# Four weight checks moved from VectorE to ScalarE, and FFN preparation work moved to other steps

### Which function is being tuned?

```python
x = x + attn(layernorm(x))        # x (4, 1024, 512), 16 heads of 32, blocks of 64
#   q, k, v, u = x @ W_qkvu.T;  q, k = silu(q), silu(k)
#   o = (q*q_decay) @ kv + ((q @ k.T) * diag_decay) @ v;  kv = block_decay*kv + (k*k_decay).T @ v
#   o = u * rmsnorm(o);  return o @ W_out.T
h = layernorm(x)
g = (h @ gate_w.T) * gate_s       # gate_w, up_w (1408, 512)
u = (h @ up_w.T) * up_s
x = x + ((silu(g) * u) @ down_w.T) * down_s
```

### What was edited?

The looks of gate0, up0, gate1 and up1 are made by ACT: the low, read as 32-bit integers (two float16 values each), goes through the absolute value, and the sum lands where DVE's maximum landed. They have a semaphore of their own. The squares of down0 and down2 go from steps 4 and 7 to steps 0 and 3, the highs of gate2 and up2 from 0 and 2 to 2 and 3, the low and look of down0 from step 17 to step 15.

```diff
-FFN_SQUARES = {4: ("down0",), 7: ("down2",), 8: ("down1",)}
-FFN_HIGHS = {0: ("gate2",), 2: ("up2",), 13: ("down0",), 15: ("down1",), 17: ("down2",)}
+FFN_SQUARES = {0: ("down0",), 3: ("down2",), 8: ("down1",)}
+FFN_HIGHS = {2: ("gate2",), 3: ("up2",), 13: ("down0",), 15: ("down1",), 17: ("down2",)}
-FFN_LOOKS = {1: ("up1",), 7: ("gate2",), 9: ("up2",), 17: ("down0",)}
+FFN_LOWS = {1: ("up1",), 7: ("gate2",), 9: ("up2",), 15: ("down0",)}
+ACT_LOOKS = ("gate0", "up0", "gate1", "up1")
+ACT_LOOKS_AT = {0: "gate1", 3: "up1"}
...
 # TensorE, look(i)
-                te.wait_ge(looked, sum(len(ps) for ps, _ in LOOKS[:i + 1]))
+                seen = [p for ps, _ in LOOKS[:i + 1] for p in ps]
+                if pieces[0] in ACT_LOOKS:
+                    te.wait_ge(act_looked, sum(p in ACT_LOOKS for p in seen))
+                else:
+                    te.wait_ge(looked, sum(p not in ACT_LOOKS for p in seen))
...
 # ACT
+            def look(p):
+                i = next(i for i, (ps, _) in enumerate(LOOKS) if p in ps)
+                n = LOOKS[i][0].index(p)
+                act.wait_ge(*low_done(p))
+                if ACT_LOOKS.index(p):
+                    act.wait_ge(act_looked, ACT_LOOKS.index(p))
+                nc.scalar.activation(junk[:], flat[p][1].bitcast(I32), ACT.Abs, accum_out=low_max[:, i, n:n + 1]).then_inc(act_looked, 1)
...
             square("gu1", ["gate1"])
+            look("gate0")
             for c in range(NT):
                 if c + 2 < NT:
                     u_out(c + 1)
+                if c == 1:
+                    look("up0")
...
             # FFN step k, behind its Silu
+                if k in ACT_LOOKS_AT:
+                    look(ACT_LOOKS_AT[k])
...
 # DVE
             p_low(0, 0)
-            look("gate0")
...
                     low("up0")
-                    look("up0")
...
             low("gate1")
-            look("gate1")
...
-                for piece in FFN_LOOKS.get(k, ()):
+                for piece in FFN_LOWS.get(k, ()):
                     low(piece)
-                    look(piece)
+                    if piece not in ACT_LOOKS:
+                        look(piece)
```

More of the change, by code:

```diff
@@ L263, in build_program @@
         w_hi, w_lo, k0_low = sem("w_hi"), sem("w_lo"), sem("k0_low")
-        looked = sem("looked")
+        looked, act_looked = sem("looked"), sem("act_looked")
+        junk = ctx.enter_context(nc.sbuf_tensor("junk", [P, PIECE // 2], BF16))
         chain, pool_chain = sem("chain"), sem("pool_chain")
```

### What does the profiler show before the change?

One profiled execution on the slowest core, in us unless ns is written; L12 is line 12 of the kernel. 1 busy time (PEld: TensorE's weight loads), 2 busy tenths in 40 slices (PEclk: granted clock), 3 DMA queues, 4 the chain that ended last, 5 costly groups with the idle time before them and its releaser, 6 DMA issues.

```text
span 203.4 us, 3718 instructions; the slowest of 8 cores (200.0 to 203.4 us)
## 1 busy us (share of the span) xinstructions
PE 177.2 (87%) x1352; PEld 118.3 (58%) x1352; DVE 158.5 (78%) x364; ACT 129.7 (64%) x253; POOL 53.4 (26%) x65
## 2 busy tenths in 40 slices
PE   7956998997999999998689989668999869869992
PEld 7932544663444546785575548526889748626551
DVE  2679689969952699999999989999596836996055
ACT  3979594976997939878569564642995498500000
POOL 1033040899005427736688500000000000000000
PEclk9999999999999999999969999996999979999998
DMA  4899405004247587920801095306000000000004
GB/s 111 274 306 345 177 35 206 3 0 148 77 190 185 125 206 157 334 81 3 286 30 52 0 213 185 123 3 208 3 0 3 3 3 0 3 3 3 0 35 175
DMA packets 8582, 21.83 MB, mean 107 GB/s; under 512 B 1008, under 2 KB 4336, under 8 KB 7408
## 3 DMA queue, kind: packets, MB, share of 16 engines
q1 hardware_dynamic: 8416, 21.50, 34.4%
q10 hardware_dynamic: 144, 0.02, 0.1%
HBM read 17.32 MB, written 1.05 MB: 90 GB/s over the span
## 4 chain that ended last, share of the span: by engine, by line
DVE 41%; PE 24%; ACT 15%; issue 10%; POOL 5%; DMA 4%; SPq 0%; POOLq 0%; DVEq 0%; ACTq 0%
PE main L467 6%; DVE kvq_up L1070 6%; PE main L560 4%; PE main L712 4%; DMA raw<-w_k 4%; PE sc_ps L712 3%; DVE kd_region L1311 3%; PE sc_ps L560 3%; ACT kvq_up L746 2%; DVE low_max L1093 2%; DVE att_h L1303 2%; DVE att_h L1136 2%; ACT stacks L746 2%; POOL rms L1442 2%; DVE att_h L1131 2%
## 5 line engine op out<-in xcount | busy, mean ns | idle before, releaser
L467 PE MATMUL main<-xto_region,kvq_up 128*128 128x512 f16 x84 | 18.4, 379 | 0.0
L560 PE MATMUL main<-pre_v,gate_region 128*128 128x256 f16 x88 | 14.8, 295 | 3.6 <-issue 2.9
L729 ACT ACTIVATE att_h<-kd_region 128x256 f16<-128x256 f32 x22 | 9.0, 411 | 10.1 <-DVE kd_region L1311 9.7
L560 PE MATMUL main<-pre_v,kvq_up 128*128 128x256 f16 x88 | 14.8, 296 | 0.0
L1361 POOL TENSOR_TENSOR tmp<-kd_region,tmp 128x512 f16<-128x512 f32 x7 | 10.8, 1544 | 13.9 <-DVE xb L1023 8.1
L467 PEld LDWEIGHTS main<-xto_region,kvq_up 128*128 128x128 f16 x84 | 8.2, 99 | 9.4
L560 PE MATMUL sc_ps<-pre_v,gate_region 128*128 128x256 f16 x88 | 13.4, 276 | 0.0
L1070 DVE SCALAR_TENSOR_TENSOR kvq_up<-raw,w_scale,kvq_up 128x2048 f16<-128x2048 f32 (+2 forms) x7 | 11.6, 1682 | 2.2 <-ACT kvq_up L729 2.2
L560 PE MATMUL sc_ps<-pre_v,kvq_up 128*128 128x256 f16 x88 | 13.2, 273 | 0.0
L560 PEld LDWEIGHTS main<-pre_v,gate_region 128*128 128x128 f16 x88 | 8.7, 105 | 6.8 <-issue 3.8
L712 PE MATMUL main<-stacks,att_h 128*128 128x512 f16 x44 | 10.0, 379 | 2.9 <-DVE att_h L1303 2.9
(11 more groups left out here) (225 smaller groups left out, 453.6 us busy)
## 6 DMA issues: line engine op xcount, KB each, us to landing
raw<-w_gate SPq DMA_DIRECT2D x2, 1024.0 KB, 6.6
raw<-w_up SPq DMA_DIRECT2D x2, 1024.0 KB, 7.1
stacks<-tmp SPq DMA_DIRECT2D x12, 128.0 KB, 2.3
stacks<-gate_region SPq DMA_DIRECT2D x12, 128.0 KB, 2.3
xa<-x_pre SPq DMA_DIRECT2D x2, 512.0 KB, 7.0
raw<-w_v SPq DMA_DIRECT2D x2, 512.0 KB, 10.3
xb<-x_own SPq DMA_DIRECT2D x1, 1024.0 KB, 13.2
raw<-w_q SPq DMA_DIRECT2D x1, 1024.0 KB, 16.3
```

What stands on the lines that cost most here:

```text
L467: last = nc.tensor.matmul(ps[:], weight(m, s, c)[:, g * P:(g + 1) * P], a[w][:, c, :], start=(c == 0 and n == 0), stop=(c == DC - 1 and n ...
L560: last = nc.tensor.matmul(ps[:, i * HALF:(i + 1) * HALF], weight(m, w, c)[:, cc * P:(cc + 1) * P], x2t[part][:, cc, tok], start=(part == 0 ...
L729: copy = lambda dst, src, **k: nc.scalar.activation(dst, src, ACT.Copy, **k)
```

### How long did it take before?

| | us |
|---|---|
| median of 3 runs | 206.65 (206.56 to 207.11) |
| the profiled execution | 205.17 |
| its span on the slowest core | 203.4 |
| TensorE busy (PE) | 177.2 (87%) |
| DVE busy | 158.5 (78%) |
| ACT busy | 129.7 (64%) |
| GpSimd busy (POOL) | 53.4 (26%) |
| share of the chain that ended last | DVE 41%, PE 24%, ACT 15%, issue 10% |

### What happened to the run time?

The edit saved 1.1% of the run time.

The changed kernel takes 204.92 us (median) against 206.75 us in the same comparison: ratio 0.9887, 95% interval 0.9839 to 0.9935. Repeated later beside other kernels it had a ratio of 0.9858 (0.9757 to 0.9960). The forecast of 202.8 us had the direction; it counted 3.9 us of gain where about 2.3 us came by the ratio (the medians are 1.8 us apart).

A forecast was written before the change was run, and what follows sets the result against it. From 83 us to the down projection it took VectorE, alternating with TensorE in the FFN steps, as the bound; gains of 1.1 + 1.3 + 1.0 + 0.5 = 3.9 us gave 202.8 us, range 199.8 to 206.2.

The forecast's parts named there:

- The loop: Attention loop: up0's look on ScalarE takes back about half of the 2.4 us saved on VectorE; 1.1 us gained.
- Up to step 4: FFN steps before 4: VectorE reaches gated(3) and up1's low about 1.2 us sooner, up1's look stays on path; 1.3 us.
- At step 16: TensorE's 2.52 us branch wait: ScalarE freed of squares in steps 4 and 7, VectorE decides sooner; 1.0 us gained.
- Ahead of the down projection: TensorE's 2.95 us wait there: low of down0 starts two steps earlier, VectorE decides sooner; 0.5 us gained.
- The other side: ScalarE's looks, squares or highs delay decayed scores or a Silu, down0's low precedes the branch; about 207.5 us; slower 0.09.

### Why was the prediction right in its direction and too large?

The main cause of the gain: the looks of gate1 and up1 no longer stand on VectorE between the attention loop and the branch of FFN step 4. With these two alone moved to ScalarE the kernel had a ratio to before of 0.9890 (0.9784 to 0.9995), and step 4 began 52.36 us after the loop's first query-state product, as a mean over the cores; with the whole change it was 52.27 us, before it 54.28 us. With only the two attention looks moved it stayed at 54.20 us and the ratio was 1.0049 (0.9996 to 1.0101). The moves of squares, highs and lows between the FFN steps gave nothing that shows: the two looks without any of them and the whole change ran side by side with mean spans of 200.02 and 200.03 us.

**The sum, 3.9 us, was 1.1 for the loop, 1.3 up to step 4, 1.0 at step 16 and 0.5 ahead of the down projection.** The runs show about 0.1 us (what step 4 gained with the attention looks alone), 1.9 us (with the other two looks alone), none, and at most 0.2 us.

**The loop (1.1 us foreseen, 0.1 us measured).** This is the first step that failed. It let the path run through VectorE here, and took the time saved on VectorE, 2.4 us less what ScalarE's own look delays, for time of the path. Before the change the path left VectorE in the third chunk on five of the 8 cores: for 11 us it ran over GpSimd's low of the decayed scores and its two computations of the gating factors. Of the chain that ended last, before (start, us, engine, what is written, line):

```profile
100.99 2.62 POOL att_h L1361
...
107.41 0.28 POOL rms L1438
...
112.30 0.33 POOLq L145
```

With the change no core's chain passes there, but two looks fewer put VectorE's work in the third chunk right behind passes that GpSimd had begun: the gating of the first chunk took 1.51 us (0.74 before), beginning 0.07 us after a GpSimd pass of 1.04 us, and the low of the decayed scores 3.15 us (1.22 before), beginning 0.22 us after one of 2.28 us. With that second pass taken from GpSimd the low took 1.21 us. The Trainium skill, "SBUF — State Buffer", section "SBUF: two separate sides", says that VectorE with two inputs in SBUF and GpSimd share a pair of ports as an exclusive lock, which the one that starts first keeps for its whole instruction; the trace agrees: the low ends at 104.70 us, 1.09 us after GpSimd's end at 103.61 us, about the 1.21 us that it takes alone. Before the change such a meeting lay elsewhere: the gating of the third chunk took 2.54 us, and takes 0.75 us now.

In sum, as means over the cores: the stretch from the second to the third query-state product fell from 7.62 to 6.82 us, that from the third to the fourth grew from 6.95 to 7.19 us (6.40 us with the GpSimd pass taken away), and the rest of the loop stayed (17.6 and 17.7 us). TensorE's clock took nothing of it: in the third and fourth chunk the granted clock lay at 0.50, the lower of its two levels (1.2 of 2.4 GHz), for about 3.4 us on five cores and about 6.8 us on three, and the loop took 37.95 to 38.06 us on all eight. These are the windows of a core with 6.8 us (window, us, busy us of each engine, granted clock, DMA):

```profile
104.00:106.00 2.00, 1.10 (x33) 1.03 (x33) 1.91 (x6) 0.36 (x2) 1.60 (x5) 0.50 0.03 8
106.00:108.00 2.00, 2.00 (x9) 1.86 (x10) 1.71 (x11) 1.14 (x3) 1.50 (x6) 0.50 0.00 0
108.00:110.00 2.00, 2.00 (x6) 0.70 (x5) 1.97 (x6) 1.65 (x1) 1.43 (x6) 0.50 0.50 119
110.00:112.00 2.00, 2.00 (x9) 0.71 (x8) 2.00 (x4) 2.00 (x3) 1.68 (x4) 0.83 0.04 12
```

Ahead of the fall TensorE had waited 1.36 us for ScalarE, and as it fell 0.87 us more for that long low. The first chunk's products with the output weights took 4.20 us on this core; on one with 3.4 us they took 2.99 us, and TensorE then waited 1.13 us for VectorE. What is left of the loop's gain, 0.48 us at step 0, is waited out: in the kernel with the attention looks alone the transposes of the last gated chunk began 45.65 us after the loop's first query-state product, and before the change 45.74 us after it.

**Up to step 4 (1.3 us foreseen, 1.9 us measured).** The mechanism was right and the term too small. The look of gate1 stood ahead of the last gated chunk, for which TensorE waited 1.10 to 1.87 us on the 8 cores; in the changed kernel it waits 0.75 us on five and not at all on three. The look of up1 does stay on the path, as foreseen: TensorE waits 1.59 us for it. But VectorE has made the lows behind it by then, so TensorE goes from the look's sum to step 4 in 1.85 us instead of 2.71 us. With these two looks alone moved, TensorE comes from step 0 to the look's sum in 12.02 us (13.05 before) and from there to step 4 in 1.88 us (2.73 before), as means over the cores: 1.03 and 0.85 us. The term of 1.3 us held the first part and little of the second.

**At step 16 (1.0 us foreseen, none measured).** This step failed whole. The prediction read TensorE's wait of 2.52 us there as partly a late flag, which VectorE would write sooner. The wait is 2.61 us after the change (2.42 and 2.40 us as means over the cores, after and before), and with the flag written 4.1 us before TensorE ended step 15 it was still 2.54 us (2.61 us on the same core with the change). What the branch does in these 2.5 us was not taken apart. The Trainium skill, "Runtime: NRT & Kernel Launch", section "Instruction fetch mechanics", says that a taken branch to code outside the loaded window fetches it by DMA before going on; no run here shows that this is it. On every core, before, with the change and with the early flag, the queues that load instructions moved one packet 3.4 to 4.0 us ahead of step 16's first product and one between 0.6 us ahead of it and 0.2 us behind it, which fits such a fetch, but for which engine these packets were was not looked into.

**Ahead of the down projection (0.5 us foreseen, at most 0.2 us measured).** From TensorE's sum of the look of down0 to its first product of down it takes 4.50 us, and took 4.74 us, as means over the cores. But with the low of down0 at its old place and the looks moved it took 4.56 to 4.83 us in three kernels, so a gain of the move is hardly clear of the spread.

**The other side.** The fear that ScalarE becomes the late engine came true in one place: in the second chunk VectorE waits 0.73 us for a high that ScalarE makes behind the look of gate0, one more part of what the loop lost.

**What stays open.** Behind step 4 the stages differ by up to 1 us between runs of kernels that are alike there (64.24 to 65.22 us), as single cores fall to the lower clock for a while: from step 4 to the sum of the third look some cores take 18.47 us and others 20.14 us in the same execution (granted clock 1.00 from 137 to 157 us on one of the former; 0.62 from 137 to 141 us on one of the latter). Whether the moves tip this one way or the other was not shown. The down projection to the end takes some 25 us and not 23.5 us on 14 of the 48 cores of the kernels with the attention looks on ScalarE, and on none of the 16 of the two without, one execution of each; whether the attention looks bring that about was not shown either.

### What carries over to other kernels?

Work taken from a busy engine pays where a wait of the limiting engine ends on that engine directly behind it; here two of four equal moves gave all of the gain that shows, and busy time alone would have credited all four. When one of two engines that block each other gets earlier, look at what the other has begun at the new moment before counting the time saved. A wait in front of a branch belongs to the flag only if moving the flag earlier moves it.

### What did the runs show that was not expected?

At the branch of step 16 TensorE did nothing for about 2.5 us, even in the kernel whose flag had been ready 4 us ahead; at the one of step 4, whose flag came 1.2 us ahead of its first product, it stood for 0.36 us. Moving two looks of 1.2 us each off VectorE changed which of its rows meet GpSimd: one row fell from 2.54 to 0.75 us and another rose from 1.22 to 3.15 us.
